# Rows of two gathers of the last tile fetched by SyncE, by byte offsets

## The diff under test

SyncE fetches slots 18 and 19 of the last tile (256 rows in place of 128), and GpSimd issues 74 gathers in place of 75. The two lists of row numbers are loaded early, VectorE multiplies them by 512 once, and SyncE addresses the tables as bytes. Rows come in batches of eight, one batch behind each of the loads of hot tables 3 to 7 and the other 27 batches behind the loads of the weights. TensorE waits for all 256 rows before it transposes the last chunk.

```diff
-SINGLY_STEP = 16
+SINGLY = 2
+SINGLY_STEP = 8
+ROW_BYTES = 4 * 128
...
-            return t == SINGLY_TILE and f == FIRST_HOT - 1
+            return t == SINGLY_TILE and f >= FIRST_HOT - SINGLY
...
+            numbers = [sp.alloc_register(f"first_byte_{i}") for i in range(SINGLY_STEP)]
+
+            def load_rows(batch):
+                k, first = divmod(batch * SINGLY_STEP, P)
+                f = FIRST_HOT - SINGLY + k
+                source = gathered_tables[f - 1].rearrange("r d -> (r d)").bitcast(U8)
+                sp.load(numbers, first_bytes_sb[0:1, k, first:first + SINGLY_STEP])
+                for i in range(SINGLY_STEP):
+                    number = sp.snap(numbers[i], min_val=0, max_val=source.shape[0] - ROW_BYTES)
+                    sp.dma_start(rows[first + i:first + i + 1, SINGLY_TILE, f, :].bitcast(U8),
+                                 source[None, bass.ds(number, ROW_BYTES)]).then_inc(singly_landed, 16)
...
+            sp.dma_start(singly_ids_sb[:], singly_ids).then_inc(singly_ids_landed, 16)
             load_table(0)
             load_table(1)
             sp.dma_start(rows[:, :, DENSE, :], r_dense_x.rearrange("(t p) d -> p t d", p=P)).then_inc(dense_landed, 16)
+            sp.wait_ge(first_bytes_ready, 1)
             for i in range(2, HOT):
                 load_table(i)
-            sp.dma_start(singly_ids_sb[:], singly_ids).then_inc(singly_ids_landed, 16)
+                load_rows(i - 2)
...
-            sp.wait_ge(singly_ids_landed, 16)
-            numbers = [sp.alloc_register(f"row_number_{i}") for i in range(SINGLY_STEP)]
-            source = gathered_tables[GATHERED - 1]
-            for first in range(0, P, SINGLY_STEP):
-                sp.load(numbers, singly_ids_sb[0:1, first:first + SINGLY_STEP])
-                for i in range(SINGLY_STEP):
-                    number = sp.snap(numbers[i], min_val=0, max_val=source.shape[0] - 1)
-                    sp.dma_start(rows[first + i:first + i + 1, SINGLY_TILE, FIRST_HOT - 1, :],
-                                 source[bass.ds(number, 1), :]).then_inc(singly_landed, 16)
+            for batch in range(HOT - 2, SINGLY * P // SINGLY_STEP):
+                load_rows(batch)
...
-                pe.wait_ge(rows_landed[t][c], 16 * len([f for f in s if f != DENSE and not singly(t, f)]))
-                if singly(t, s[-1]):
-                    pe.wait_ge(singly_landed, 16 * P)
+                if singly(t, s[0]):
+                    pe.wait_ge(singly_landed, 16 * P * SINGLY)
+                else:
+                    pe.wait_ge(rows_landed[t][c], 16 * len([f for f in s if f != DENSE]))
...
+            dve.wait_ge(singly_ids_landed, 16)
+            dve.tensor_scalar(first_bytes_sb[:], singly_ids_sb[:], ROW_BYTES, None, ALU.mult).then_inc(first_bytes_ready, 1)
```

More of the change, by code:

```diff
@@ L31 @@
 I32 = mybir.dt.int32
+U8 = mybir.dt.uint8
 ALU = mybir.AluOpType
@@ L125, in build @@
         ids_sb = sb("ids_sb", [P, TILES, GATHERED], I32)
-        singly_ids_sb = sb("singly_ids_sb", [1, P], I32)
+        singly_ids_sb = sb("singly_ids_sb", [1, SINGLY, P], I32)
+        first_bytes_sb = sb("first_bytes_sb", [1, SINGLY, P], I32)
         hot_ids_sb = sb("hot_ids_sb", [HOT, BATCH], I32)
@@ L177, in build @@
         singly_landed = sem("singly_landed")
+        first_bytes_ready = sem("first_bytes_ready")
         rows_landed = [[sem(f"rows_landed_{t}_{c}") for c in range(CHUNKS)] for t in range(TILES)]
@@ L628 @@
         "ids": ids[:, gathered].reshape(TILES, P, GATHERED).transpose(1, 0, 2),
-        "singly_ids": ids[SINGLY_TILE * P:(SINGLY_TILE + 1) * P, gathered[-1]].reshape(1, P),
+        "singly_ids": ids[SINGLY_TILE * P:(SINGLY_TILE + 1) * P, gathered[-SINGLY:]].T.reshape(1, SINGLY, P),
         "hot_ids": ids[:, hot].T,
```

## What the kernel has to compute

```python
e = jnp.stack([tbl_0[ids[:, 0]], ..., tbl_25[ids[:, 25]]], axis=1)
combined = jnp.concatenate([sparse_x, dense_x[:, None, :]], axis=1)
interact = jnp.einsum('bfd,bgd->bfg', combined, combined)
z = interact[:, _TRIU_I, _TRIU_J]          # pairs i < j of the 27 vectors
h = jnp.concatenate([z.reshape(z.shape[0], -1), r_dense_x], axis=1)
h = jnp.maximum(h @ W_top1 + b_top1, 0.0)  # 479 -> 512
h = jnp.maximum(h @ W_top2 + b_top2, 0.0)  # 512 -> 256
y = h @ W_top3                             # 256 -> 1
```

## Baseline

| what | value |
| --- | --- |
| time, median of three runs | 124.55 us (124.36 to 124.79) |
| profiled execution, time | 124.43 us |
| profiled execution, span | 122.6 us |
| mean granted clock of TensorE | 0.972 |
| TensorE busy with matmuls | 106.9 us, 87% |
| VectorE busy | 81.3 us, 66% |
| ScalarE busy | 78.3 us, 64% |
| GpSimd busy | 76.0 us, 62%, of it 74.0 us in 75 indirect DMAs |
| SyncE, row fetches | 128 issues of 0.5 KB |

### One profiled run, no edit

How to read it: one execution, slowest core, us unless ns; L and a number is a source line. 1 busy time by engine, 2 the same in 40 slices (tenths; PEclk the granted TensorE clock), 3 DMA queues, 4 the chain that set the end, 5 groups by cost and what they waited for, 6 DMA issues and landing times.

```text
span 122.6 us, 2479 instructions
## 1 busy us (share of the span) xinstructions
PE 106.9 (87%) x724; PEld 94.9 (77%) x724; DVE 81.3 (66%) x198; ACT 78.3 (64%) x197; POOL 76.0 (62%) x82
## 2 busy tenths in 40 slices
PE   6969999959999896729999969999948999787993
PEld 6938878838877785719998969998938998777790
DVE  6499989999985279783206998217997112899411
ACT  4499999998993579571136995147992052897031
POOL 6888787888787877777787878777787830000000
PEclk9999999999999999995899999999997799999999
DMA  2986547257894211212121212121121210000000
GB/s 47 292 187 210 166 104 217 78 178 195 301 361 108 65 49 55 62 45 64 44 68 49 66 44 65 44 62 55 44 65 47 65 51 0 0 0 0 5 0 1
DMA packets 5960, 10.90 MB, mean 89 GB/s; under 512 B 2454, under 2 KB 3607, under 8 KB 5818
## 3 DMA queue, kind: packets, MB, share of 16 engines
q1 hardware_dynamic: 3532, 5.80, 16.2%
q0 software_dynamic: 2400, 4.92, 14.2%
q10 hardware_dynamic: 14, 0.01, 0.1%
HBM read 10.73 MB, written 0.00 MB: 88 GB/s over the span
## 4 chain that ended last, share of the span: by engine, by line
POOL 55%; issue 18%; PE 15%; DVE 8%; DMA 2%; POOLq 1%; ACT 0%; DVEq 0%
POOL rows L305 53%; DVE z L233 7%; PE ps_m L419 4%; PE ps_g L419 3%; PE ps_m L446 3%; DMA rows<-tbl_dram,ids_sb 2%; PE ps_g L402 2%; PE ps_t L363 1%; POOL xt L299 1%; POOLq L115 1%; PE ps_m L347 1%; PE ps_g L425 1%; PE ps_m L425 1%; DVE z L476 1%; ACT h L600 0%
## 5 line engine op out<-in xcount | busy, mean ns | idle before, releaser
L305 POOL DMA_INDIRECT rows<-tbl_dram,ids_sb x75 | 74.0, 987 | 22.7 <-issue 22.7
L233 DVE COPY z<-ps_g 32x56 f32<-32x56 f32 x128 | 32.5, 254 | 13.1 <-PE ps_g L402 11.4
L233 ACT COPY z<-ps_g 32x56 f32<-32x56 f32 (+1 forms) x128 | 32.6, 255 | 9.3 <-PE ps_g L402 7.5
L402 PE MATMUL ps_g<-xt 128*123 128x112 f32 x256 | 30.4, 273 | 1.4 <-DVE z L233 1.1
L402 PEld LDWEIGHTS ps_g<-xt 128*123 128x123 f32 x256 | 28.6, 187 | 2.9 <-DVE z L233 2.0
L499 DVE TENSOR_TENSOR onehot<-ps_g,codes_sb 125x1024 fp32r<-125x1024 f32 (+1 forms) x14 | 20.2, 1483 | 1.6 <-PE ps_g L321 1.6
L363 PE MATMUL ps_t<-ident,rows 128*128 128x128 f32 x80 | 12.7, 277 | 8.9 <-DMA rows<-tbl_dram,ids_sb 8.9
L363 PEld LDWEIGHTS ps_t<-ident,rows 128*128 128x128 f32 x80 | 9.3, 141 | 11.3 <-DMA rows<-tbl_dram,ids_sb 10.5
L339 PE MATMUL ps_m<-onehot,hi 125*128 125x512 f32 x56 | 15.2, 409 | 1.1 <-ACT hi L553 1.1
L568 ACT ACTIVATE distance<-ps_g,codes_sb 125x512 f32<-125x512 f32 x21 | 13.1, 721 | 1.9 <-PE ps_g L321 1.8
L339 PE MATMUL ps_m<-onehot,lo 125*128 125x512 f32 x56 | 13.9, 390 | 0.0
(11 more groups left out here) (36 smaller groups left out, 85.4 us busy)
## 6 DMA issues: line engine op xcount, KB each, us to landing
table<-tbl_dram SPq DMA_DIRECT2D x7, 448.0 KB
rows<-tbl_dram SPq DMA_DIRECT2D x128, 0.5 KB
rows<-tbl_dram,ids_sb POOLq DMA_INDIRECT x75, 2.5
w1p_sb<-w_pairs_dram SPq DMA_DIRECT2D x1, 1024.0 KB, 7.6
w_sb<-w_dram SPq DMA_DIRECT2D x1, 512.0 KB
table<-tbl_dram SPq DMA_DIRECT2D x7, 52.0 KB
rows<-r_dense_x_dram SPq DMA_DIRECT2D x1, 256.0 KB, 5.3
w1d_sb<-w_dense_dram SPq DMA_DIRECT2D x1, 256.0 KB, 4.6
```

The costliest lines, as they stand in the source:

```text
L233: last = copy(dst, src)
L305: pool.indirect_dma_start(out=rows[:, t, f, :], out_offset=None, in_=gathered_tables[f - 1], in_offset=bass.IndirectOffsetOnAxis(ap=ids_sb ...
L402: last = pe.matmul(ps_g[0:GRAM_ROWS, n % 2, g // GPB, at:at + GROUP * COLS], vectors[:, b * ROWS:b * ROWS + GRAM_ROWS], xt[:, b:b + GROUP, ...
```

## A guess before measuring

SyncE's row fetches were to bound the kernel: 27 late batches of 3.35 us from about 35 to 125 us, last row landed at 127, plus 21 us of tail, giving 148 us, range 131 to 168.

## Measured

Run time went up by 38.6%.

The changed kernel takes 172.25 us (median of 6 runs, 172.09 to 173.93) against 124.67 us (median of 6 runs, 124.36 to 146.7): a ratio of 1.386 with a 95% interval of 1.379 to 1.393. The 146.7 us is a single slow run of the kernel before and is not in the ratio; the other five lie between 124.36 and 124.84. The changed kernel is slower by 48 us. The forecast had the direction and the place, but with 148 us and a range of 131 to 168 it was too low.

What follows compares the result with a forecast made beforehand.

Steps and rivals of the forecast that it cites:

- Taking a gather from GpSimd buys about nothing: GpSimd, tail: TensorE waits for the gather issued at 89.83 us, not the dropped one at 98.56, so dropping gains about nothing.
- SyncE's queue becomes the end: SyncE, late rows: 27 batches take 90 us, to 125; the last tile waits 25 us for SyncE.
- A row at 0.30 us: SyncE, each single row: 0.30 us after the change instead of 0.43 us without loads, since the multiplication goes.
- A load of eight at 0.95 us: SyncE, each batch: loading eight numbers takes 0.95 us instead of 1.23 for sixteen, making a batch 3.35 us.
- The start and the landing: SyncE, late batches: they start at about 35 us; the last row lands some 2 us after 125, at 127.
- The tail of 21 us: TensorE, last chunk: from the transposes at 101.53 to the end at 122.6 the kernel needs 21 us.
- The strongest way to the other side: SyncE: only 0.225 us a row shows, loads cost 0.6; 27 x 2.4 = 65 us, time 124.3; within 0.3% chance 0.06.

## Review

### Why the prediction had the direction and missed the size

**The cause.** The kernel became 48 us slower because SyncE issues 256 rows one after another at 0.49 us each, and TensorE waits for the last of them: 44.0 us of idle time in front of the transposes of slots 18 and 19, the last two gathered tables of the last tile. With only one gather's 128 rows left to SyncE, and all else of the change in place, the kernel took 126.35 us. With GpSimd at the changed kernel's 74 gathers, 128 single rows, and one plain DMA in place of the other 128, it took 125.28 us. Both lie near the 124.4 us of before.

**Taking a gather from GpSimd buys about nothing: right.** The prediction's reason was that TensorE waits for an earlier gather of that tile, and reads the one taken away only behind layer 2 of the tile before. With SyncE in time, the kernel with 74 gathers took 125.16 to 125.30 us in three of four runs and the one with 75 gathers 125.41 and 125.42 in two of four, so the gather is worth 0.1 to 0.3 us. It is not quite nothing, because in both of these kernels the last gather came late enough for TensorE to wait about 0.4 us for it.

**SyncE's queue becomes the end: right.** The late rows, the 216 that come behind the weights, start at 37.88 us and the last one is issued at about 145.9, 44 us after the 101.5 at which the kernel before needed them.

**A row at 0.30 us: wrong, and the step that failed.** The prediction put a row of before at 0.43 us, of which 0.13 us had no line in the profile, and took these 0.13 us for arithmetic which the byte offsets would remove. (It names eight loads within the 63.39 us and divides with seven, which is the number that lies in it.) Nearly all of the 0.13 is gaps between the sequencer's instructions, and they largely stay: 0.12 of 0.41 us a row with row numbers, 0.10 of 0.39 with byte offsets. Measured is 0.39 us a row: 0.228 for the issue, 0.063 for two moves and about 0.10 in three gaps. With row numbers put back in the changed kernel the 216 late rows took 5.7 us longer, so a byte offset saves 0.027 us a row, where the prediction counted 0.13 (0.43 to 0.30). This alone is 216 x 0.09 = 19 us.

**A load of eight at 0.95 us: too high.** The prediction estimated this below the 1.23 us of a load of sixteen; it took 0.78. With the late rows' numbers loaded sixteen at a time a load took 1.23 us, as before, and the kernel 166.05 us. By the Trainium skill, page "DMA: Bandwidth & Descriptors", section "Latency and other measured facts", a tensor_load has a floor of about 600 ns; the shortest load of the changed kernel took 0.715 us, which agrees. A batch of eight cost 3.95 us instead of the 3.35 forecast, 27 x 0.60 = 16 us in all.

**The start and the landing.** The prediction had SyncE free for the 27 late batches at 35 us; they begin when the last bias is issued, at 37.0. Five early batches and the table loads between them leave the last early batch's rows from 30.55 to 33.55. The last row landed 1.2 us after its issue began and 1.0 us after it ended; the prediction added 2 us. The 27 batches took 108.9 us in the trace, 2 us more than 27 times 3.95, since five of them hold a gap of 0.33 to 0.35 us, one every 20.6 us.

**The tail of 21 us: 23.4.** From the last transposes at 146.97 to the end at 170.4 the kernel needs 2.3 us more than from 101.53 to 122.6 before. The windows of the changed kernel show why (busy us and count of each engine, then granted clock, DMA share, GB/s):

```profile
103.00:147.00 44.00, 0.03 (x1) 0.03 (x1) 0.42 (x1) 0.18 (x1) 0.00 (x0) 0.53 0.01 1
147.00:152.20 5.20, 5.20 (x24) 4.27 (x25) 0.38 (x1) 0.37 (x1) 0.00 (x0) 0.50 0.00 0
152.20:170.40 18.20, 14.47 (x108) 12.83 (x107) 10.20 (x39) 9.57 (x36) 0.00 (x0) 0.97 0.00 1
```

TensorE stood still for 44 us and the granted clock fell to its lower level, 1.2 GHz. The work after the wait began at that level, the first unit of products with it, in 3.59 us, where the same unit took 1.96 us before:

```profile
148.60 3.59 PE ps_g L415 x16
```

The Trainium skill, page "TensorE: Matmul & The Clock Gate", Part 1, gives 1.2 GHz for the idle and 2.4 GHz for the busy engine; the trace agrees with 0.53 in the idle stretch and 0.97 once the engine had been at work again.

**The sum.** 148 forecast, plus 16 for the batches, 2 for the start, 2 for the long gaps, less 1 for the landing, plus 2.3 for the tail, plus 1.9 by which the time exceeds the span (172.25 against 170.4; the prediction ended in span and called it time): 171, against 172.25 measured. The 1 us left is rounding in these terms.

**The strongest way to the other side: rightly held unlikely.** The prediction gave a chance of 0.06 to an unchanged time. That needed SyncE to be done in time, with 27 batches at 2.4 us. To end when it is needed a late row may cost (101.5 - 1.2 - 37.9) / 216 = 0.29 us with its share of the load. The issue alone takes 0.228, and the moves and gaps that it can't shed bring it to 0.39, without a load.

**What was not foreseen.** With SyncE in time the rest of the change still costs 0.9 to 1.0 us. In the kernel with 75 gathers, the last one is issued at 99.25 us instead of 98.56 and lands late enough for TensorE to wait for it. The 0.7 us come from one gather, whose issue takes 1.67 us instead of 0.95: it starts at 35.98, while VectorE cuts a hot table's low half (35.61 to 36.83), and ends 0.8 us after the cut, as does every gather's issue in these traces that starts more than 0.2 us before the end of such a cut. Before, that cut began at 36.14, just after a gather's issue had begun. This is argued from the traces, not shown by a run.

### What to carry to other kernels

A queue that issues many small transfers one by one is an engine with its own time, though the profile counts it as not busy: multiply the start-to-start time of one by their number before moving work onto it. Take that time from the trace as it is, gaps between instructions included, and believe only that part will go whose instruction the change removes. Before work is taken from the engine that paces the kernel, look which of its items is waited for; one behind the last wait buys little (0.1 to 0.3 us here).

### What the runs showed of the hardware

- SyncE's sequencer leaves 0.02 to 0.04 us between instructions without a row; with three instructions a row that is 0.10 of 0.39 us. With row numbers, whose fused operation takes 44 ns instead of 34, a row costs 0.027 us more in all.
- A load of registers from SBUF costs 0.78 us for eight numbers and 1.23 for sixteen, and the rows behind it don't overlap it.
- The pace of row issues did not depend on the other traffic: a batch of eight took 3.95 us with the DMA engines busy for 0.7 to 0.8 (from 37.01) and 3.95 us with them at 0.01 (from 121.80).
- Every 20.6 us SyncE's sequencer shows one gap of 0.33 to 0.35 us in the late batches, five in all; the cause is open.
- GpSimd's issue of an indirect DMA takes 0.94 us. Started inside VectorE's 1.2 us operation lo<-table,hi, it ends about 0.8 us after that operation, and so takes up to 2.00 us. This is the coincidence of two rows, seen five times in the kernel before and five times with one gather's rows left to SyncE.
